# Four of five selectors and the first weight layer on two row halves, side by side, in an edge loop with new orders

## The diff under test

The first weight layer becomes one fp32 matmul per half group of 256 columns, with weights and edge features on rows 64 to 127, so the high and low copies of the edge features, and what makes them on ScalarE and VectorE, go away. The four paired selectors use rows 0 to 63 only, and write two neighbouring banks at once; VectorE multiplies both in one instruction of 1,024 columns. TensorE's order puts first layer, selectors, second layer and ninth chunk into one stretch of half-row matmuls. The hidden values move from `ps_hw` to `ps_qr`, `qt` has four buffers instead of two, `weigh` is split in two, and all loop bodies are reordered. The core of the diff:

```diff
-            def edge_high(j, c):
-                landed(act, ea_in, j, c, 32)
-                past(act, hid_ps, j, c, 2)
-                act.activation(ea_hl[:, c % 2, :], ea2[:, c % 2, :], ACT.Copy).then_inc(eah_ok, 1)
-
             def front_x(j, c):
                 done(act, xt_ps, j, c)
-                past(act, z_ok, j, c, 2, NJ)
+                past(act, z_ok, j, c, 2, NS)
                 act.activation(xt[:, c % 2, :], ps_xw[:, :], ACT.Copy).then_inc(xt_ok, 1)
 
             def front_h(j, c):
                 done(act, hid_ps, j, c)
                 past(act, wv_ps, j, c, 1)
-                act.activation(hid[:, :], ps_hw[:, :], ACT.Relu, bias=b1kv[:, :]).then_inc(hid_ok, 1)
+                act.activation(hid[:, :], ps_qr[:, :], ACT.Relu, bias=b1kv[:, :]).then_inc(hid_ok, 1)
...
             def body(j, c):
+                s = batch_at(c, 10)
+                if live_batch(j, s):
+                    batch_turned(j, s)
+                if live(j, c + 2):
+                    front_x(j, c + 2)
+                if live(j, c):
+                    outer_high(j, c, 2)
+                    outer_high(j, c, 3)
+                s = batch_at(c, 8)
+                if live_batch(j, s):
+                    batch_scores(j, s)
                 if live(j, c - 1):
                     scores_high(j, c - 1)
                 if live(j, c + 1):
-                    front_h(j, c + 1)
-                s = batch_at(c, 8)
-                if live_batch(j, s):
-                    batch_scores(j, s)
+                    outer_high(j, c + 1, 0)
+                    weights_v(j, c + 1)
+                    outer_high(j, c + 1, 1)
+                if live(j, c + 2):
+                    front_h(j, c + 2)
+                if live(j, c - LAG):
+                    rows(j, c - LAG)
                 s = batch_at(c, 9)
                 if live_batch(j, s):
                     batch_exponents(j, s)
-                if live(j, c + 1):
-                    outer_high(j, c + 1, 0)
                 if live(j, c + 2):
-                    front_x(j, c + 2)
-                if live(j, c + 1):
-                    front_q(j, c + 1)
-                    outer_high(j, c + 1, 1)
-                if live(j, c + 1):
-                    weights_v(j, c + 1)
-                    outer_high(j, c + 1, 2)
-                s = batch_at(c, 10)
-                if live_batch(j, s):
-                    batch_turned(j, s)
-                if live(j, c + 1):
-                    outer_high(j, c + 1, 3)
-                if live(j, c + 2):
-                    edge_high(j, c + 2)
-                if live(j, c - LAG):
-                    rows(j, c - LAG)
+                    front_q(j, c + 2)
             steps(act, body)
...
-            def hidden(j, c):
-                done(pe, eal_ok, j, c)
-                past(pe, wv_ok, j, c, 1)
-                pe.matmul(ps_hw[:, :], wt_h[:, W1KV, :], ea_hl[:, c % 2, :], start=True, stop=False)
-                pe.matmul(ps_hw[:, :], wt_l[:, W1KV, :], ea_hl[:, c % 2, :], start=False, stop=True
-                          ).then_inc(hid_ps, 1)
+            def hidden(j, c, f):
+
+                if f == 0:
+                    landed(pe, ea_in, j, c)
+                    past(pe, qt_ok, j, c, 1)
+                    s = (c - 12) // BG
+                    if not isinstance(j, int) or c >= 12:
+                        done_batch(pe, bturn_ok, j, s, 4)
+                edges = slice(f * HG, (f + 1) * HG)
+                return pe.matmul(ps_qr[:, edges], w1kv[D:P, :], ea[D:P, c % 2, edges], start=True, stop=True)
...
-                pe.matmul(bank[2 + (NJ * c + i) % 2][:, :], sel[:, i, :], s3[:, c % 4, :], start=True, stop=True
-                          ).then_inc(shb_ps, 1)
+                if not isinstance(j, int) or c * NS + i >= 1:
+                    done(pe, z_ok, j, c, NS, i - NS)
+                if i < 2:
+                    for k in range(2):
+                        mm = pe.matmul(ps_s[:, k, :], sel[0:D, 2 * i + k, :], s3[0:D, c % 4, :], start=True, stop=True)
+                else:
+                    mm = pe.matmul(ps_s[:, 0, :], sel[:, NINTH, :], s3[:, c % 4, :], start=True, stop=True)
+                mm.then_inc(shb_ps, 1)
...
+            def halves(j, c, f):
+
+                if live(j, c + 2):
+                    mm = hidden(j, c + 2, f)
+                    if f == 1:
+                        mm.then_inc(hid_ps, 1)
+                if live(j, c + 1):
+                    spread(j, c + 1, f)
+
             def body(j, c):
+                s = batch_at(c, 10)
+                if live_batch(j, s):
+                    batch_turn(j, s, c)
+                if live(j, c):
+                    products(j, c, 0)
+                halves(j, c, 0)
                 if live(j, c + 1):
-                    spread(j, c + 1, 0)
-                    spread(j, c + 1, 1)
+                    weights(j, c + 1)
+                if live(j, c):
+                    ninth(j, c)
+                halves(j, c, 1)
+                if live(j, c):
+                    products(j, c, 1)
+                    products(j, c, 2)
+                if live(j, c - LAG):
+                    row_turn(j, c - LAG)
+                if live(j, c):
+                    products(j, c, 3)
                 if live(j, c + 2):
-                    x_turn(j, c + 2)
-                if live(j, c - 2):
-                    scores(j, c - 2)
+                    q_turn(j, c + 2)
                 if live(j, c + 1):
-                    hidden(j, c + 1)
-                    q_turn(j, c + 1)
-                for i in range(NF):
-                    if live(j, c):
-                        products(j, c, i)
-                    if i + 2 < NJ and live(j, c + 1):
-                        spread(j, c + 1, i + 2)
-                    if i == 1 and live(j, c + 1):
-                        weights(j, c + 1)
-                    if i == 1 and live(j, c):
-                        ninth(j, c)
-                    s = batch_at(c, 10)
-                    if i == 1 and live_batch(j, s):
-                        batch_turn(j, s, c)
-                    if i == 2 and live(j, c - LAG):
-                        row_turn(j, c - LAG)
+                    spread(j, c + 1, 2)
+                if live(j, c - 1):
+                    scores(j, c - 1)
+                if live(j, c + 3):
+                    x_turn(j, c + 3)
             steps(pe, body)
...
             def outer(j, c, i):
 
-                done(dve, shb_ps, j, c, NJ, i + 1 - NJ)
-                if i == 0:
-                    done(dve, xt_ok, j, c)
-                    past(dve, acc_ps, j, c, 2)
-                if i == NF:
+                done(dve, shb_ps, j, c, NS, i + 1 - NS)
+                if i < 2:
+                    if i == 0:
+                        done(dve, xt_ok, j, c)
+                        past(dve, acc_ps, j, c, 2)
+                    if not isinstance(j, int) or c >= 1:
+                        done(dve, zl_ok, j, c, NLOW, i + 1 - 2 * NLOW)
+                    both = xt[:, c % 2, :].rearrange("p (o g) -> p o g", o=1).to_broadcast([P, 2, G])
+                    dve.tensor_tensor(z[:, 2 * i:2 * i + 2, :], ps_s[:, :, :], both, ALU.mult).then_inc(z_ok, 1)
+                else:
                     past(dve, ninth_ps, j, c, 1)
-                dve.tensor_tensor(z[:, i, :], bank[2 + (NJ * c + i) % 2][:, :], xt[:, c % 2, :], ALU.mult
-                                  ).then_inc(z_ok, 1)
+                    dve.tensor_tensor(z[:, NINTH, :], ps_s[:, 0, :], xt[:, c % 2, :], ALU.mult).then_inc(z_ok, 1)
...
-            def edge_low(j, c):
-                done(dve, eah_ok, j, c)
-                dve.tensor_tensor(ea_hl[D:P, c % 2, :], ea2[D:P, c % 2, :], ea_hl[D:P, c % 2, :].bitcast(F32),
-                                  ALU.subtract).then_inc(eal_ok, 1)
...
             def body(j, c):
-                if live(j, c - 1):
-                    weigh(j, c - 1)
-                if live(j, c + 1):
-                    outer(j, c + 1, 0)
-                if live(j, c - LAG):
-                    weigh_values(j, c - LAG)
-                if live(j, c + 1):
-                    outer(j, c + 1, 1)
                 if live(j, c - LAG):
                     sum_values(j, c - LAG)
                 if live(j, c + 1):
-                    outer_low(j, c + 1, 0)
-                    outer(j, c + 1, 2)
-                    outer(j, c + 1, 3)
+                    outer(j, c + 1, 0)
                     key_query(j, c + 1)
+                if live(j, c):
+                    outer_low(j, c, 1)
+                if live(j, c - 1):
+                    scores_low(j, c - 1)
                 s = batch_at(c, 8)
                 if live_batch(j, s):
                     batch_maxima(j, s)
+                if live(j, c + 1):
+                    outer_low(j, c + 1, 0)
+                    outer(j, c + 1, 1)
+                if live(j, c + 1 - LAG):
+                    weigh_values(j, c + 1 - LAG)
```

(110 more changed lines are left out.)

## The program it belongs to

```python
def tensor_product(x_e, sh, w, C):
    acc = sh[:, 0:1] * (x_e @ C[:, 0, :])
    for s in range(1, S):
        acc = acc + sh[:, s:s + 1] * (x_e @ C[:, s, :])
    return acc * w

def mlp2(x, w1, b1, w2, b2):
    return jax.nn.relu(x @ w1 + b1) @ w2 + b2
...
wk = mlp2(edge_features, k_w1, k_b1, k_w2, k_b2)
wv = mlp2(edge_features, v_w1, v_b1, v_w2, v_b2)
k = tensor_product(x_dst, edge_sh, wk, Cqk).reshape(-1, H, DQK)
v = tensor_product(x_dst, edge_sh, wv, Cv).reshape(-1, H, DV)
attn = jnp.einsum('ehd,ehd->eh', q[edge_src], k)
# softmax of attn over the edges of each node, then the weighted sum of v by node
```

## The kernel as it stood

| what | value |
|---|---|
| median of 3 runs | 2789.62 us (2781.43 to 2792.14) |
| the profiled execution's own time | 2784.98 us |
| its span in the trace | 2783.1 us |
| TensorE (PE) busy, whole span | 2375.9 us, 85% |
| VectorE (DVE) busy | 2362.2 us, 85% |
| ScalarE (ACT) busy | 1354.1 us, 49% |
| GpSimd (POOL) busy | 1839.4 us, 66% |

### One profiled run, no edit

How to read it: one execution, slowest core, us unless ns; L and a number is a source line. 1 busy time by engine, 2 the same in 40 slices (tenths; PEclk the granted TensorE clock), 3 DMA queues, 4 the chain that set the end, 5 groups by cost and what they waited for, 6 DMA issues and landing times.

```text
span 2783.1 us, 46389 instructions
## 1 busy us (share of the span) xinstructions
PE 2375.9 (85%) x12225; PEld 1637.2 (59%) x12225; DVE 2362.2 (85%) x3147; ACT 1354.1 (49%) x2644; POOL 1839.4 (66%) x1744
## 2 busy tenths in 40 slices
PE   2111589999999999999999999999999999999832
PEld 2000256666666666666666766666666666667521
DVE  7676467899999989999899989999899999999835
ACT  2100345555555555555555555555555555555411
POOL 2553277777777777777777777777777777776021
PEclk8555689999999999999999999999999999999956
DMA  8985222445454445555444544545455455455341
GB/s 246 257 203 143 69 75 78 134 150 149 149 149 147 149 141 149 147 148 147 140 149 144 149 143 146 147 146 148 141 148 147 147 147 148 147 146 148 100 130 49
DMA packets 228746, 399.33 MB, mean 143 GB/s; under 512 B 62545, under 2 KB 93061, under 8 KB 227944
## 3 DMA queue, kind: packets, MB, share of 16 engines
q1 hardware_dynamic: 165910, 277.42, 31.8%
q0 software_dynamic: 53904, 110.47, 16.5%
q10 hardware_dynamic: 8634, 8.07, 0.9%
HBM read 312.84 MB, written 82.94 MB: 142 GB/s over the span
## 4 chain that ended last, share of the span: by engine, by line
PE 74%; DVE 9%; DMA 5%; issue 5%; SPq 2%; POOL 2%; ACT 0%; DVEq 0%; POOLq 0%; ACTq 0%
PE bank L1179 15%; PE bank L1181 12%; PE bank L1180 12%; PE bank L1202 7%; PE bank L1191 7%; PE bank L1207 6%; DMA keep_c<-keep_d 3%; PE bank L1227 3%; PE bank L1259 3%; PE bank L1174 2%; PE bank L1156 2%; DVE run_c L1438 2%; DVE z_l L1684 2%; PE bank L1163 1%; PE bank L1162 1%
## 5 line engine op out<-in xcount | busy, mean ns | idle before, releaser
L791 POOL DMA_INDIRECT gathered<-xtab_d,src_g x784 | 833.6, 1063 | 346.6 <-issue 203.7
L791 POOL DMA_INDIRECT gathered<-qtab_d,dst_g x784 | 823.3, 1050 | 256.4 <-issue 234.8
L1677 DVE TENSOR_TENSOR xa_t<-bank,r_r 128x512 f32<-128x512 f32 x980 | 652.7, 683 | 149.2 <-PE bank L1202 143.1
L1179 PE MATMUL bank<-z_h,wt_h 128*128 128x512 f32 x1568 | 709.8, 453 | 12.4 <-DVE val L1706 11.4
L1181 PE MATMUL bank<-z_h,wt_l 128*128 128x512 f32 x1568 | 619.6, 395 | 0.7 <-issue 0.6
L1180 PE MATMUL bank<-z_l,wt_h 128*128 128x512 f32 x1568 | 617.4, 394 | 0.0
L1684 DVE TENSOR_TENSOR z_l<-xa_t,z_h 128x1024 fp32r<-128x1024 f32 x392 | 477.2, 1217 | 42.9 <-ACT z_h L933 41.8
L933 ACT ACTIVATE z_h<-xa_t 128x512 fp32r<-128x512 f32 x784 | 476.7, 630 | 9.4 <-DVE xa_t L1677 7.6
L1179 PEld LDWEIGHTS bank<-z_h,wt_h 128*128 128x128 f32 x1568 | 300.0, 191 | 208.4 <-issue 153.6
L1202 PE MATMUL bank<-s,sel 128*128 128x512 bf16 x980 | 349.4, 389 | 7.7 <-issue 5.7
L943 ACT ACTIVATE kq_h<-h_all 128x512 fp32r<-128x512 f32 x196 | 124.1, 633 | 458.2 <-DVE h_all L1703 458.2
(11 more groups left out here) (248 smaller groups left out, 3896.7 us busy)
## 6 DMA issues: line engine op xcount, KB each, us to landing
nrow_d<-x_r SPq DMA_DIRECT2D x196, 288.0 KB
ea<-in_ea_t SPq DMA_DIRECT2D x392, 128.0 KB
exb<-exd_d SPq DMA_DIRECT2D x196, 256.0 KB
dmb<-exd_d SPq DMA_DIRECT2D x196, 256.0 KB
ea_c<-in_ea_t SPq DMA_DIRECT2D x56, 448.0 KB
gathered<-xtab_d,src_g POOLq DMA_INDIRECT x784
gathered<-qtab_d,dst_g POOLq DMA_INDIRECT x784
keep_c<-keep_d SPq DMA_DIRECT2D x56, 112.0 KB
```

Source lines behind the costliest of these rows:

```text
L791: rows_in = pool.indirect_dma_start(rows[:, c % 4, k, :], None, table, bass.IndirectOffsetOnAxis(ap=picked[:, s, at:at + 1], axis=0))
L1179: pe.matmul(ps[:, :], wt_h[rows, w, :], high, start=start, stop=False)
L1677: dve.tensor_tensor(z[:, i, :], bank[2 + (NJ * c + i) % 2][:, :], xt[:, c % 2, :], ALU.mult).then_inc(z_ok, 1)
```

## A guess before measuring

TensorE was taken to bound the edge loop; 0.52 us saved per group, 196 times, gave 102 us, less some 15 us allowed for new waits: likeliest 2,705 us, range 2,675 to 2,775 us.

## Timing with the edit

Change in run time: +4.0%.

The changed kernel takes 2896.79 us (median of 4 runs, 2885.67 to 2905.16), the kernel before 2785.52 us beside it. The ratio is 1.0396, with a 95% interval of 1.0348 to 1.0443: slower, where faster was forecast. The profiled execution took 2901.37 us, its span is 2899.5 us.

What follows compares the result with a forecast made beforehand.

Steps and rivals of the forecast that it cites:

- TensorE set the pace: Edge loop before the change: TensorE busy 1,974 of 2,000 us at full clock, 11.56 us per group.
- VectorE's work: VectorE in the edge loop: falls from about 10.6 to below 10 us per group and still fits into 11.05.
- the gain on TensorE: First layer and selectors in the edge loop: 1.61 - 0.23 - 0.86 = 0.52 us saved per group, 102 us in all.
- 0.86 was counted: Two stretches per group with first layer beside selectors on TensorE: about 0.43 us each, 0.86 together, if pairs overlap.
- the time of the gathers: GpSimd's gathers in the edge loop: busy time plus idle time called issue, 10.7 us per group, close to the limit.
- the 11.05 us to which TensorE was counted down: TensorE's time per group in the edge loop after the change, 11.05 us against 11.56 before.
- The strongest way to the other side: Edge loop: no fp32/bf16 overlap, TensorE waits about 0.35 us per group for VectorE, near 2,840 us; slower overall 0.11.

## Afterwards

### Why the prediction was wrong

Right: TensorE set the pace before the change. With two of the four query gathers left out, the kernel before took 2783.24 us against 2786.48 us, at 11.56 us per group either way, so gathers did not bound it. VectorE's work also fell as forecast, from 10.6 to 9.9 us per group.

Right in kind, but not as counted: the gain on TensorE. A first-layer matmul on one row half and two selectors on the other were expected to overlap and cost 0.43 us a stretch, and the whole change to be worth 0.52 us per group. One group in the timeline of the changed kernel:

```profile
1519.54 0.48 PE L1163 MATMUL ps_qr<-ea,w1kv 64*128 64x256 f32 x1
1519.55 0.60 PE L1200 MATMUL ps_s<-s,sel 64*128 64x512 bf16 x2
1519.86 0.38 PE L1163 MATMUL ps_qr<-ea,w1kv 64*128 64x256 f32 x1
1519.99 0.38 PE L1187 MATMUL ps_xw<-hid,w2kv 64*128 64x256 f32 x1
...
1521.80 0.38 PE L1163 MATMUL ps_qr<-ea,w1kv 64*128 64x256 f32 x1
...
1522.35 0.50 PE L1175 MATMUL ps_k<-z_h,wt_h 128*128 128x512 f32 x1
```

The first stretch takes 0.45 us to the start of the second layer, the other 0.55 us to the start of the full-row products: fp32 and bf16 on two row halves do overlap. With half of the query gathers left out in both kernels, a group takes 10.81 us after the change and 11.56 us before, a gain of 0.75 us, and the kernel 2620.95 us. But the gain does not all come from the two stretches. In the means of the traces, 600 to 2,400 us, the time from TensorE's first half-row matmul to the next full-row product is 1.92 us before and 2.86 us in the changed kernel with fewer gathers: 0.94 us more, where 0.86 was counted. Six full-width passes of 0.23 us go away for it, so this part is worth about 6 x 0.23 - 0.94 = 0.44 us, an estimate. The other 0.31 us comes from the rest of the new order; which part of it was not isolated.

Wrong, and the step that failed: the time of the gathers. The prediction took GpSimd's busy time and gaps from the trace of before, 10.7 us per group, as a fixed cost that just fits. It is not fixed. Of the gathers' time before, 0.97 us per group is time in which a gather is held by VectorE, and that part depends on VectorE's order.

The 10.7 us was also too low as it stood. It leaves out the pauses before gathers that the trace puts down to something other than "issue", and the copies of row numbers. GpSimd's waits for TensorE in the kernel before, 600 to 2,600 us (us in total, times, longest):

```profile
POOL gathered L791 <- PE bank L1156: 94.3, 139, 2.8
...
POOL gathered L791 <- PE bank L1174: 2.2, 1, 2.2
```

Of these 96.5 us, 140 x 0.30 = 42 us are the pause that stands before every gather. So GpSimd had some 54 us of 2,000 to spare and needed about (2,000 - 54) / 173 = 11.25 us per group, an estimate, which is more than the 11.05 us to which TensorE was counted down. With gathers held as before, the change could then have gained about 0.3 us per group: less than forecast, but still faster.

The main cause of the slowdown: VectorE's new order holds GpSimd's gathers about twice as long, 1.92 us per group instead of 0.97, and that turns the gathers into the bound. A gather takes 0.945 us when it starts beside a VectorE instruction with an input in PSUM, or none. When it starts beside one with both inputs in SBUF and is held, it ends 0.82 us (the median) after that instruction ends. The mean gather rose from 1.06 to 1.19 us, GpSimd's need to 12.22 us per group, and TensorE waits 1.13 us per group for gathered queries. What it gained is given back, and 0.66 us more: 11.56 to 12.22.

Three runs bear it out. Two of a group's four query gathers left out, and nothing else changed, brought the changed kernel from 2896.79 to 2620.95 us: gathers are the bound, though this run alone doesn't tell what makes them slow. The 1.22 us low-part subtractions in two halves each, the same work, brought it to 2750.25 us, ratio 0.987 to before. VectorE's order alone altered brought it to 2808.93 us, ratio 1.0094, though 2,680 to 2,780 us had been expected of it. In the changed kernel and in the last two group time less held time is 10.3 us, within 0.1.

Why the new order holds longer, as far as the trace tells: a released gather ends 0.82 us after the VectorE instruction, the next starts 0.30 us later, so 1.1 us after it. Behind the second of a group's two low-part subtractions the new order has a double selector product of 1.13 us from start to start, and then the weighing of values. In the timeline the gather after a held one starts 0.07 us into that weighing, and waits for all of it (1.42 us). From 800 to 1,800 us that is the rule: the 72 gathers beside the weighing start a median of 0.07 us into it, where 44 started 0.33 us into it before. In the old order two single selector products, with a PSUM input, follow the first subtraction, and behind the second stands mostly the edge subtraction (two SBUF inputs, but 0.69 us). The shares by instruction say the same: low parts hold a gather to 1.57 us in the mean where they held it to 1.22, weighing to 1.42 instead of 1.16; of the 0.95 us that the held time grew per group, low parts make 0.66 us and weighing 0.31 us. That the steps lock in this way was read from the trace, and the altered order shows only that order matters; which pair of steps is worth how much stays open.

That the two SBUF inputs are what matters rests on the traces: a double selector product from PSUM and a subtraction in SBUF, both 128x1024 and 1.22 us, leave a gather at 0.95 us and at 1.57 us. No run moved an input from one memory to the other. The Trainium skill, page "SBUF — State Buffer", section "Who interferes with whom", says that a VectorE instruction with two SBUF inputs contends with a GpSimd instruction that reads SBUF. The traces agree for these gathers, which read their row numbers from SBUF, with the numbers above.

The strongest way to the other side, as the prediction put it, was that the pairs don't overlap and TensorE waits for VectorE's double products and weighing, near 2,840 us. Neither happened: the pairs overlap, and TensorE's waits in the loop name gathers (184.9 us of 2,000) and no VectorE instruction.

### What to carry to other kernels

When an engine has little slack under the bound, ask what its busy time is made of: part of it can be waiting inside an instruction, and that part moves with another engine's order. Count its need as the whole stretch less what it truly waits for others, not as busy time and one kind of pause. With indirect gathers from GpSimd beside VectorE work, sort VectorE's instructions by where their inputs lie, and keep those with both inputs in SBUF short or apart. A cheap test of which engine bounds a loop is to leave out part of one engine's work and see whether the time follows: here 276 us in one kernel and 3 us in the other.

### What the runs showed of the hardware that was not expected

- A gather of 128 rows is held by VectorE instructions with both inputs in SBUF (subtraction, product and scan alike) and not by those with one input in PSUM, up to 1.57 us in the mean against 0.95 us.
- A run of such instructions without a gap can hold a gather throughout: 3.29 us, ending 0.82 us after the last of four. Most gathers beside such a run are released at the end of the first instruction; what decides is open.
- A short wait can cost TensorE more than its length. One of its waits in the changed kernel (2.72 us before 1503.81) is followed by a stretch at the lower level of 1.2 GHz. The four query transposes there and, where TensorE doesn't wait, in the run with two of four query gathers left out, then the granted clock behind the wait (the column after POOL), timeline and busy time by engine:

```profile
1503.81 1.11 PE L1170 MATMUL ps_qr<-ident,gathered 128*128 128x128 f32 x4 [2.72 <-DMA gathered<-qtab_d,dst_g]
```

```profile
1503.78 0.60 PE L1170 MATMUL ps_qr<-ident,gathered 128*128 128x128 f32 x4
```

```profile
1503.80:1506.80 3.00, 3.00 (x13) 2.82 (x14) 1.42 (x2) 0.60 (x1) 2.27 (x3) 0.51 0.46 135
```

1.11 us against 0.60, at a granted clock of 0.51 over 3 us. Most waits are not followed so: after one of 2.70 us, before 1160.02, the four transposes took 0.65 us, and of 163 such sets from 600 to 2,600 us nine took over 0.8 us. Over the loop the changed kernel's clock is 0.98 against 1.00, and as gathers set its pace, no run shows that this cost time.
